# A perceiver layer on one core: a new order between attention and experts, with the low part of the normalised rows made by GpSimd

## The chip, the cores and the metric

The kernel runs on one core of a Trainium2 chip. The metric is the device time of one execution in microseconds (us). The engines of the core are TensorE (PE in the profile, its weight loads PEld), VectorE (DVE), ScalarE (ACT), GpSimd (POOL) and SyncE (SP), which issues all DMAs here.

## The reference

One layer over 256 tokens of width 1024, with three residual blocks, each behind a layernorm:

```python
x = x + xattn(layernorm(x), ctx_2048, mask)       # softmax over masked rows of a context of 25088
x = x + attn(layernorm(x), Wqa, Wqb, Wkva, Wkvb, Wout)   # 16 heads, causal, rotary part of 64
x = x + ffn(layernorm(x), gate_w, w1, b1, ...)    # 8 experts, top 2, plus a shared expert
# ffn: logits = xt @ gate_w; top_p, top_i = top_k(softmax(logits), 2)
#   each expert takes at most 40 tokens per choice, in order of the tokens
#   (positions by cumsum of the one-hot); y = gelu(buf @ w1 + b1) @ w2 + b2 + gelu(buf @ wd) @ wu
#   out = sum over choices of tok * keep * w
#       + 0.2 * (gelu(xt @ sw1 + sb1) @ sw2 + sb2 + gelu(xt @ swd) @ swu)
```

All tensors are float32.

## The kernel before

Each engine runs its own list of instructions, written out by hand in the order in which they are to go; between engines there are only semaphores. A `wait_ge` holds the whole list of its engine. The 256 tokens lie as two tiles of 128 partitions (`NT` = 2) by 1024 columns, in `x_sb`, which also carries the residual.

Many matmuls are done in two parts: a float32 value is copied by ScalarE into a rounded high part (`hi`), VectorE subtracts it from the value for the low part (`lo`), and TensorE multiplies hi by hi, hi by lo and lo by hi. This holds for the Wout rows and attention outputs, for the expert weights (`half(e, n)` on each engine: one half weight tile of 128x2048, L517 on ScalarE, L806 on VectorE), for the normalised rows `fN` (`fN_s`) and for their transposes `fT` (`hT_s`).

The stages in order: context attention (`ps` L1022 is its last matmul), layernorm 1 with its transposes (`layernorm_turn(1)`, L959), the low-rank projections (L1034, L1040, L1045), 16 heads, each with a share of Wout (`head_out`, L1128, sums in banks 0 to 3 of PSUM over all heads, bank 2t + a for tile t and half a). Then comes the stage of the change:

- VectorE adds the four banks to `x_sb` (L778), zeroes `gate_swd` (L858), takes statistics of both tiles (L613, L616, L618); ScalarE takes the square root of both variances (L429); VectorE normalises the tiles (L622).
- TensorE transposes them (L959); ScalarE and VectorE drain the transposes from PSUM into `fT` (L434, L628). ScalarE makes the high part of the rows for both tiles at once (L560), VectorE the low part (L870); the same for the transposes (L564, L874).
- TensorE computes the gate logits and the first layer of the shared adapter in one run (L1270); ScalarE copies the logits (L569, `logT`), TensorE turns them (L1274), and VectorE and ScalarE make softmax, top 2 and one-hot (L878 to L899, with the exponential L573).
- TensorE does the first half tile of the shared expert, `half(0, 0)` (L1224), then three small matmuls for the positions of the tokens in their experts' lists (L1281 to L1283). VectorE makes the selection `sel` from them (L903, L906).
- TensorE gathers the rows of all experts as a product of `fN_s` and `sel`, in 8 steps (L1152), drained by ScalarE (L578) and VectorE (L918) in turn, turns the selection (L1294), and the loop over the experts begins (36 half tiles in each round).

SyncE loads the gate weights once `x2_ready` is at 4 and `gate_zeroed` is set, and the expert weights into a ring of six slots, each again once the low part of the half before it in the slot is made. GpSimd has no list of its own. The clock of TensorE is granted by the chip, at 2.4 or 1.2 GHz (1.00 and 0.50 in the profile).

Of the kernel before, what the change touches and what calls it, by code (L numbers as in the profile page):

```python
# [23 lines left out]
F32 = mybir.dt.float32  # L24
# [19 lines left out]
H = 16  # L44
# [5 lines left out]
E = 8  # L50
TOPK = 2
CAP = int(TOK * 1.25 / E)
SLOTS = TOPK * CAP
# [35 lines left out]
def build(nc, x, ctx, mask, Wqa, Wqb, Wkva, Wkvb, Wout, gate_w, w1, b1, w2, b2, wd, wu,  # L89
          sw1, sb1, sw2, sb2, swd, swu, consts, out):  # L90
    with ExitStack() as stack:
# [3 lines left out]
        def sem(name):  # L95
            return stack.enter_context(nc.semaphore(name))
# [195 lines left out]
        wout_hi_done, wout_lo_done = sem("wout_hi_done"), sem("wout_lo_done")  # L292
        wout_used = sem("wout_used")
        x2_ready = sem("x2_ready")
# [131 lines left out]
        def _(act):  # L426
            def layernorm_sd(n):
                act.wait_ge(ln_var_ready[n], 1)
                nc.scalar.activation(ln_sd[:, :], ln_var[:, :], ACT.Sqrt).then_inc(ln_sd_ready[n], 1)  # L429
# [126 lines left out]

            layernorm_sd(2)
            layernorm_drain(2, 1.0, fT)
            act.wait_ge(ln_h_ready[2], NT)
            nc.scalar.activation(fN_s[0], fN, ACT.Copy).then_inc(fN_hi_done, 1)  # L560
            act.wait_ge(lnT_act[2], NT)
            act.wait_ge(lnT_dve[2], NT)
            for t in range(NT):
                nc.scalar.activation(hT_s[0][:, :, t * P:(t + 1) * P], fT[:, :, t * P:(t + 1) * P], ACT.Copy)\  # L564
                    .then_inc(norm_hi, 1)
            act.sem_inc(gelu_done, 1)
            half(0, 0)
            act.wait_ge(gate_ps, 1)
            nc.scalar.activation(logT, ps[0:E, 4, 0:TOK], ACT.Copy).then_inc(logT_ready, 1)  # L569
            half(0, 1)  # L570
            act.wait_ge(g_neg_ready, 1)
# [29 lines left out]
        def _(dve):  # L601
# [146 lines left out]
            for s in range(H + 4):  # L748
# [17 lines left out]
                if 0 <= s - 3 < H:  # L766
# [6 lines left out]
                                            ALU.subtract).then_inc(wout_lo_done, 1)  # L773
            dve.wait_ge(wout_used, H)
            for t in range(NT):
                for a in range(2):
                    xs = x_sb[:, t, a * HALF:(a + 1) * HALF]
                    last = nc.vector.tensor_tensor(xs, xs, ps[:, 2 * t + a, :], ALU.add)  # L778
                    last.then_inc(x2_ready, 1)
            dve.wait_ge(x2_ready, NT * 2)  # L780

# [20 lines left out]
            def half(e, n):  # L802
# [39 lines left out]
                if n == COMBINE + 5:  # L842
                    add_expert(e, (2, 3))
                    dve.wait_ge(comb_added, 4 * e + 4)
# [12 lines left out]

            nc.vector.memset(gate_swd, 0.0).then_inc(gate_zeroed, 1)  # L858
# [3 lines left out]
            layernorm(2, fN)  # L862
            nc.vector.memset(ga_st[3 * AR:3 * AR + 2, :].bitcast(F32), 1.0)
            nc.vector.memset(gs[AR:AR + 1, :], 1.0)
            nc.vector.memset(ct_e[:, :].bitcast(F32), 0.0)
            nc.vector.memset(y_all[:, NT * E * SLOTS:4 * HALF].bitcast(F32), 0.0)
            nc.vector.memset(tok_w_e[:, :], 0.0)
            layernorm_drain(2, 1.0, fT)
            dve.wait_ge(fN_hi_done, 1)
            nc.vector.tensor_tensor(fN_s[1], fN, fN_s[0].bitcast(F32), ALU.subtract).then_inc(fN_lo_done, 1)  # L870
            dve.wait_ge(norm_hi, NT)
            for t in range(NT):
                at = (slice(None), slice(None), slice(t * P, (t + 1) * P))
                nc.vector.tensor_tensor(hT_s[1][at], fT[at], hT_s[0][at].bitcast(F32), ALU.subtract).then_inc(norm_lo, 1)  # L874
            dve.wait_ge(b1T_ready, 1)
            half(0, 0)
            dve.wait_ge(log_ps, 1)
            link(nc.vector.tensor_reduce(g_max[:, :], ps[:, 7, 0:NT * E].rearrange("p (t e) -> p t e", t=NT), X, ALU.max))  # L878
# [20 lines left out]
            link(nc.vector.tensor_scalar(far[:, :, :], flat, -1000.0, 1000.0, ALU.mult, ALU.add))  # L899
            half(0, 1)  # L900

            dve.wait_ge(pos_ps, 1)
            link(nc.vector.tensor_tensor(slot[:, :, :], far[:, :, :],  # L903
                                         ps[:, 2, 0:NT * E * TOPK].rearrange("p (t n) -> p t n", t=NT), ALU.add))
            for t in range(NT):
                nc.vector.tensor_tensor(sel[:, t, :].rearrange("p (n s) -> p n s", s=CAP),  # L906
                                               cst[:, C_I40:C_I40 + CAP].unsqueeze(1).broadcast_to([P, E * TOPK, CAP]),
                                               slot[:, t, :].unsqueeze(2).broadcast_to([P, E * TOPK, CAP]), ALU.is_equal)\
                    .then_inc(sel_ready, 1)
            for t in range(NT):  # L910
# [5 lines left out]
            for c in range(NC):  # L916
                dve.wait_ge(gather_ps, c + 1)
                nc.vector.tensor_copy(xs_all[:, c, GROUP:2 * GROUP], ps[:, 2 * (c % 2) + 1, 0:GROUP]).then_inc(all_dve, 1)  # L918
            expert_rows_lo(0)
            half(0, 2)  # L920
            dve.wait_ge(combT_ready, 4)

# [24 lines left out]


        @block.tensor
        def _(pe):  # L950
            mm, turn = nc.tensor.matmul, nc.tensor.transpose

            def layernorm_turn(n, hN=hN):
                for t in range(NT):
                    pe.wait_ge(ln_h_ready[n], t + 1)
                    for a in range(2):
                        for c in range(4):
                            cc = 4 * a + c
                            last = turn(ps[:, 2 * t + a, c * P:(c + 1) * P], hN[:, t, cc * P:(cc + 1) * P], ident)  # L959
                        last.then_inc(lnT_ps[n], 1)  # L960
                pe.wait_ge(lnT_act[n], NT)
                pe.wait_ge(lnT_dve[n], NT)

# [64 lines left out]


            layernorm_turn(1)  # L1030
            pe.wait_ge(wq_in, 32)
# [109 lines left out]

            pe.sem_inc(w_used, SPLIT)

            def gather(c):
# [32 lines left out]
            def half(e, n):  # L1177
# [67 lines left out]
                for q in range(STEPS):  # L1245
                    if n == FIRST_HALF["w1", q] + 2:
# [4 lines left out]
                        last.then_inc(a_turned, 1)  # L1251
                if n == COMBINE:
                    pe.wait_ge(sgelu_done, e + 1)
                    combine(e, (0, 1))
# [23 lines left out]
            half(0, 0)  # L1278
            pe.wait_ge(onehot_ready, 1)
            n = E * TOPK  # L1280
            mm(ps[:, 2, 0:n], upperb[:, :], onehotb[:, 0, :], start=True, stop=True)  # L1281
            mm(ps[:, 2, n:2 * n], onesb[:, :], onehotb[:, 0, :], start=True, stop=False)
            mm(ps[:, 2, n:2 * n], upperb[:, :], onehotb[:, 1, :], start=False, stop=True).then_inc(pos_ps, 1)  # L1283
            pe.wait_ge(sel_ready, NT)
            pe.wait_ge(fN_lo_done, 1)
            for c in range(NC):
# [75 lines left out]
```

## Time and profile before

| | |
|---|---|
| median of 3 runs | 1253.68 us (1252.59 to 1258.39) |
| the profiled execution | 1252.57 us, its span 1250.8 us |
| TensorE busy | 1178.7 us, 94% |
| VectorE busy | 932.6 us, 75% |
| ScalarE busy | 808.8 us, 65% |
| GpSimd busy | 0.2 us |
| mean granted clock of TensorE | 0.986 |

Busy shares are means over stages that have different limits. The chain of work that ended last is followed back from the last instruction, at each step to what released it; a piece of it is a start, a duration and what ran. In a row of the timeline a bracket gives the idle time of the engine ahead of the instruction and what ended it.

### The profile page before, as it was taken

Reading aid. Unit: us, or ns where it says so; the run is one execution under the profiler, and the core shown is the slowest. Engines: PE = TensorE matmul, PEld = TensorE weight load, DVE = VectorE, ACT = ScalarE, POOL = GpSimd, SP = SyncE. Lnnn points to the kernel's source line nnn. Section 1 sums busy time; section 2 is a strip of 40 time slices with the busy share of each in tenths; the row PEclk is TensorE's granted clock in tenths of the full one; section 3 lists DMA queues with packets and bytes.
Section 4 is the critical chain, followed back from the end, with each engine's and each line's share of the span. In section 5 each row is a group of like instructions: output and inputs, shape, how many; then the busy total and the mean of one; then the engine's idle time right before and its main releaser. Section 6 shows DMA issues by size and latency. Waiting matters only on the chain.

```text
span 1250.8 us, 19640 instructions
## 1 busy us (share of the span) xinstructions
PE 1178.7 (94%) x7362; PEld 930.8 (74%) x7362; DVE 932.6 (75%) x954; ACT 808.8 (65%) x1002; POOL 0.2 (0%) x4
## 2 busy tenths in 40 slices
PE   4997999977999999999999999999999999999998
PEld 3446577757877877887778788877877787788775
DVE  4213344456799879978996998799789969996995
ACT  1110343325878678868876886878588867877792
POOL 0000000000000000000000000000000000000000
PEclk9997999999999999999999999999999999999998
DMA  7506000072799989989998999899989989998990
GB/s 260 234 1 269 0 1 1 1 216 81 269 334 373 320 288 347 367 288 310 360 354 272 339 365 349 266 347 362 318 296 335 372 272 330 355 351 283 333 361 35
DMA packets 206991, 331.89 MB, mean 265 GB/s; under 512 B 15722, under 2 KB 165565, under 8 KB 206190
## 3 DMA queue, kind: packets, MB, share of 16 engines
q1 hardware_dynamic: 206958, 331.44, 77.3%
q8 instruction: 22, 0.36, 0.1%
q14 instruction: 11, 0.09, 0.0%
HBM read 330.36 MB, written 1.05 MB: 265 GB/s over the span
## 4 chain that ended last, share of the span: by engine, by line
PE 70%; ACT 10%; DVE 10%; issue 8%; DMA 1%; SPq 0%; DVEq 0%; ACTq 0%
PE ps L1211 12%; PE ps L1200 9%; PE ps L1241 7%; PE ps L1205 7%; PE ps L1224 7%; PE ps L1216 6%; ACT w_hi L517 6%; DVE w_lo L806 5%; PE ps L1128 4%; PE ps L1022 2%; PE ps L993 2%; ACT late L550 2%; PE ps L1100 1%; DVE x_sb L799 1%; PE ps L1068 1%
## 5 line engine op out<-in xcount | busy, mean ns | idle before, releaser
L806 DVE TENSOR_TENSOR w_lo<-raw,w_hi 128x2048 fp32r<-128x2048 f32 x288 | 655.4, 2287 | 115.4 <-ACT w_hi L517 115.1
L517 ACT ACTIVATE w_hi<-raw 128x2048 fp32r<-128x2048 f32 x288 | 541.1, 1907 | 80.1 <-PE ps L1241 25.6
L1200 PE MATMUL ps<-xs_hl,w_hi 128*128 128x160 f32 x2048 | 325.2, 255 | 0.0
L1200 PEld LDWEIGHTS ps<-xs_hl,w_hi 128*128 128x128 f32 x2048 | 316.2, 189 | 5.3
L1205 PE MATMUL ps<-w_lo,xs_hl 128*80 128x256 f32 x1024 | 293.7, 287 | 12.9 <-DVE w_lo L806 12.9
L1205 PEld LDWEIGHTS ps<-w_lo,xs_hl 128*80 128x80 f32 x1024 | 154.6, 151 | 28.9 <-DVE w_lo L806 24.6
L1211 PE MATMUL ps<-w_hi,hid_hi 128*80 128x512 f32 x512 | 162.3, 398 | 9.0 <-DVE hid_lo L822 9.0
L1211 PE MATMUL ps<-w_hi,hid_lo 128*80 128x512 f32 x512 | 160.0, 393 | 0.0
L1216 PE MATMUL ps<-w_lo,hid_hi 128*80 128x512 f32 x512 | 139.1, 393 | 0.0
L550 ACT ACTIVATE late<-late,b_e 128x80 f32<-128x80 f32 x256 | 71.8, 353 | 86.5 <-DVE late L819 86.5
L1216 PEld LDWEIGHTS ps<-w_lo,hid_hi 128*80 128x80 f32 x512 | 75.6, 148 | 42.9
L1211 PEld LDWEIGHTS ps<-w_hi,hid_lo 128*80 128x80 f32 x512 | 75.6, 148 | 42.1
L1211 PEld LDWEIGHTS ps<-w_hi,hid_hi 128*80 128x80 f32 x512 | 68.0, 149 | 35.1 <-issue 9.0
L752 DVE TENSOR_REDUCE s_max<-ps 128x1 f32<-128x128 f32 x16 | 4.7, 292 | 49.2 <-PE ps L1101 49.2
L544 ACT ACTIVATE late<-ps 80x512 f32<-80x512 f32 x64 | 37.1, 579 | 6.1 <-PE ps L1200 6.1
L819 DVE TENSOR_TENSOR late<-late,ps 128x320 f32<-128x320 f32 x64 | 30.8, 481 | 8.5 <-PE ps L1250 8.5
L1224 PE MATMUL ps<-hT_hi,w_hi 128*128 128x256 f32 x256 | 36.2, 284 | 0.4 <-DVE hT_lo L874 0.4
L1224 PE MATMUL ps<-hT_hi,w_lo 128*128 128x256 f32 x256 | 36.0, 283 | 0.0
L1224 PE MATMUL ps<-hT_lo,w_hi 128*128 128x256 f32 x256 | 35.9, 283 | 0.0
L1241 PE MATMUL ps<-w_hi,shid_hi 128*128 128x512 f32 x128 | 34.4, 390 | 0.0
L1224 PEld LDWEIGHTS ps<-hT_hi,w_hi 128*128 128x128 f32 x256 | 33.3, 191 | 1.3 <-DVE hT_lo L874 0.5
L1241 PE MATMUL ps<-w_hi,shid_lo 128*128 128x512 f32 x128 | 34.2, 389 | 0.0
(233 smaller groups left out, 1272.3 us busy)
## 6 DMA issues: line engine op xcount, KB each, us to landing
raw<-in_L_ffn_w_dram SPq DMA_DIRECT2D x256, 1024.0 KB, 6.6
raw<-in_L_ffn_sw_dram SPq DMA_DIRECT2D x32, 1024.0 KB, 7.7
ring<-in_L_attn_Wout_dram SPq DMA_DIRECT2D x4, 2048.0 KB, 15.2
ring<-in_ctx_dram SPq DMA_DIRECT2D x2, 2048.0 KB, 9.3
ring<-in_L_attn_Wkvb_dram SPq DMA_DIRECT2D x1, 4096.0 KB, 24.0
ring<-in_L_attn_Wqb_dram SPq DMA_DIRECT2D x1, 3072.0 KB, 17.6
late<-in_L_ffn_wu_dram SPq DMA_DIRECT2D x24, 128.0 KB
arena<-in_L_attn_Wkva_dram SPq DMA_DIRECT2D x1, 1280.0 KB, 16.4
```

Of the source, the lines that this page charges most:

```text
L517: nc.scalar.activation(w_s[0][:, n % SPLIT, :], raw[:, n % RAW, :], ACT.Copy).then_inc(w_hi_done, 1)
L544: nc.scalar.activation(a_sb, ps[0:SLOTS, 2, :], ACT.Copy).then_inc(a_copied, 1)
L550: last = nc.scalar.activation(hid[:, j, :], hid[:, j, :], ACT.Gelu, bias=b1_e[:, 4 * k + j:4 * k + j + 1])
L806: nc.vector.tensor_tensor(w_s[1][:, n % SPLIT, :], raw[:, n % RAW, :], w_s[0][:, n % SPLIT, :].bitcast(F32), ALU.subtract).then_inc(w_lo_d ...
L819: nc.vector.tensor_tensor(hid, hid, turned, ALU.add).then_inc(turned_added, 1)
L1128: last = mm(ps[:, 2 * t + a, :], attn_s[part][:, g % 2, t * P:(t + 1) * P], wout_s[wpart][:, g % 2, a * HALF:(a + 1) * HALF], start=(g == ...
L1200: last = mm(two_parts[:, x, j].rearrange("p h s -> p (h s)"), hi[:, c, j * P:(j + 1) * P], xs_hl[:, c].rearrange("p h s -> p (h s)"), star ...
L1205: mm(ps[0:SLOTS, 2, x * TOK:(x + 1) * TOK], xs_hl[:, i // 2, 0, :], lo[:, i // 2, :], start=(i == 0), stop=(i == 2 * NC - 2))
L1211: mm(ps[0:SLOTS, 4 + a, :], hid_s[part][:, k % 2, 2 * x + j, :], hi[:, j, a * HALF:(a + 1) * HALF], start=(k == 0 and x == 0 and j == 0 an ...
L1216: last = mm(ps[0:SLOTS, 4 + a, :], hid_s[0][:, k % 2, 2 * x + j, :], lo[:, j, a * HALF:(a + 1) * HALF], start=False, stop=False)
L1224: last = mm(ps[:, 6 + x, j * TOK:(j + 1) * TOK], w[:, c, j * P:(j + 1) * P], hT_s[act_part][:, c, :], start=(c == 0 and act_part == 0 and ...
L1241: last = mm(ps[:, S_BANKS[r], :], shid_s[part][:, 2 * x + j, (r // 2) * P:(r // 2 + 1) * P], w[:, j, (r % 2) * HALF:(r % 2 + 1) * HALF], s ...
```

## The change

- Behind the last head TensorE signals tile 0's Wout sums (`wout_tile`) ahead of tile 1's, and VectorE goes tile by tile: residual, statistics and normal form of tile 0 around those of tile 1. ScalarE takes the root tile by tile.
- ScalarE's first weight copy `half(0, 0)` goes ahead of the roots, `half(0, 1)` ahead of the copy of the logits; drains and high parts go tile by tile. All drains but one are ScalarE's.
- GpSimd makes the low part of the rows, tile by tile, and four memsets that VectorE made; VectorE waits for them (`pads_set`) ahead of `ct_e`, TensorE ahead of the first combine.
- On VectorE the low part of weight half 1 goes behind the selection, that of half 0 between the low parts of the transposes, and the token weights behind half 2.
- The three position matmuls go into the shared half (`positions()`), ahead of its last 8 matmuls.
- `fill` adds matmuls on constants whose result nothing reads: 17 ahead of the transposes of layernorm 1; 8, 3 and 2 ahead of, between and behind those of layernorm 2.

The diff, cut to its core:

```diff
 # ScalarE
-            layernorm_sd(2)
-            layernorm_drain(2, 1.0, fT)
-            act.wait_ge(ln_h_ready[2], NT)
-            nc.scalar.activation(fN_s[0], fN, ACT.Copy).then_inc(fN_hi_done, 1)
-            act.wait_ge(lnT_act[2], NT)
-            act.wait_ge(lnT_dve[2], NT)
-            for t in range(NT):
+            def drain(t, a):
+                act.wait_ge(lnT_ps[2], 2 * t + a + 1)
+                nc.scalar.activation(fT[:, 4 * a:4 * a + 4, t * P:(t + 1) * P],
+                                     ps[:, 2 * t + a, :].rearrange("p (c q) -> p c q", c=4), ACT.Copy).then_inc(lnT_act[2], 1)
+            def tokens_hi(t):
                 nc.scalar.activation(hT_s[0][:, :, t * P:(t + 1) * P], fT[:, :, t * P:(t + 1) * P], ACT.Copy)\
                     .then_inc(norm_hi, 1)
+            def rows_of_tile_hi(t):
+                act.wait_ge(ln_h_ready[2], t + 1)
+                nc.scalar.activation(fN_s[0][:, t, :], fN[:, t, :], ACT.Copy).then_inc(fN_hi_done, 1)
             act.sem_inc(gelu_done, 1)
+            act.wait_ge(wout_used, H)
             half(0, 0)
+            for t in range(NT):
+                act.wait_ge(ln_var_ready[2], t + 1)
+                nc.scalar.activation(ln_sd[:, t:t + 1], ln_var[:, t:t + 1], ACT.Sqrt).then_inc(ln_sd_ready[2], 1)
+            drain(0, 0)
+            drain(0, 1)
+            act.wait_ge(lnT_act[2], 2)
+            tokens_hi(0)
+            rows_of_tile_hi(0)
+            drain(1, 0)
+            act.wait_ge(lnT_act[2], 3)
+            act.wait_ge(lnT_dve[2], 1)
+            tokens_hi(1)
+            rows_of_tile_hi(1)
+            half(0, 1)
             act.wait_ge(gate_ps, 1)
             nc.scalar.activation(logT, ps[0:E, 4, 0:TOK], ACT.Copy).then_inc(logT_ready, 1)
-            half(0, 1)
 # VectorE
+            dve.wait_ge(wout_tile, 1)
+            residual(0)
+            tile_stats(0)
+            dve.wait_ge(wout_used, H)
+            residual(1)
+            nc.vector.memset(gate_swd[:, :, E:AR], 0.0).then_inc(gate_zeroed, 1)
+            tile_normal(0)
+            tile_stats(1)
+            tile_normal(1)
...
+            nc.vector.memset(tok_w_e[:, :], 0.0)
+            tokens_lo(0)
+            dve.wait_ge(lnT_ps[2], 4)
+            nc.vector.tensor_scalar(fT[:, 4:8, P:2 * P], ps[:, 3, :].rearrange("p (c q) -> p c q", c=4), 1.0, None, ALU.mult)\
+                .then_inc(lnT_dve[2], 1)
             dve.wait_ge(b1T_ready, 1)
             half(0, 0)
+            tokens_lo(1)
             dve.wait_ge(log_ps, 1)
...
-            half(0, 1)
-
             dve.wait_ge(pos_ps, 1)
...
+            half(0, 1)
             for c in range(NC):
                 dve.wait_ge(gather_ps, c + 1)
 # GpSimd
+        @block.gpsimd
+        def _(pool):
+            pool.wait_ge(wout_used, H)
+            pool.wait_ge(x2_ready, NT * 2)
+            for t in range(NT):
+                pool.wait_ge(fN_hi_done, t + 1)
+                nc.gpsimd.tensor_tensor(fN_s[1][:, t, :], fN[:, t, :], fN_s[0][:, t, :].bitcast(F32), ALU.subtract)\
+                    .then_inc(fN_lo_done, 1)
+                pool.wait_ge(fN_lo_done, t + 1)
+            nc.gpsimd.memset(ct_e[:, :].bitcast(F32), 0.0).then_inc(pads_set, 1)
...
 # TensorE
+            def fill(bank, count):
+                for _ in range(count):
+                    mm(ps[:, bank, 0:TOK], cst[:, 0:P], b1T[:, 0:TOK], start=True, stop=True)
             def layernorm_turn(n, hN=hN):
                 for t in range(NT):
+                    if n == 2:
+                        fill(6, 3 if t else 8)
                     pe.wait_ge(ln_h_ready[n], t + 1)
...
+                if n == 2:
+                    fill(6, 2)
+                    pe.wait_ge(lnT_act[n], 3)
+                    pe.wait_ge(lnT_dve[n], 1)
...
+            fill(4, 17)
             layernorm_turn(1)
...
                 for t in range(NT):
+                    if g == H - 1 and t == 1:
+                        last.then_inc(wout_tile, 1)
...
                             if w is lo:
                                 pe.wait_ge(w_lo_done, NHALF * e + n + 1)
+                                if j == 1 and isinstance(e, int) and e == 0 and n == 0:
+                                    positions()
...
             pe.wait_ge(sel_ready, NT)
-            pe.wait_ge(fN_lo_done, 1)
+            pe.wait_ge(fN_lo_done, NT)
             for c in range(NC):
                 gather(c)
```

## Rows read from the trace of the kernel before

**Rows 1.** The page: span, busy time of each engine, two costly groups.

```profile
span 1250.8 us, 19640 instructions
PE 1178.7 (94%) x7362; PEld 930.8 (74%) x7362; DVE 932.6 (75%) x954; ACT 808.8 (65%) x1002; POOL 0.2 (0%) x4
...
L806 DVE TENSOR_TENSOR w_lo<-raw,w_hi 128x2048 fp32r<-128x2048 f32 x288 | 655.4, 2287 | 115.4 <-ACT w_hi L517 115.1
L517 ACT ACTIVATE w_hi<-raw 128x2048 fp32r<-128x2048 f32 x288 | 541.1, 1907 | 80.1 <-PE ps L1241 25.6
```

**Rows 2.** Windows: length, busy time (count) by engine, granted clock, DMA share, GB/s.

```profile
93.50:94.00 0.50, 0.04 (x1) 0.00 (x0) 0.42 (x1) 0.00 (x0) 0.00 (x0) 1.00 0.00 0
...
96.50:97.00 0.50, 0.00 (x0) 0.00 (x0) 0.50 (x2) 0.00 (x0) 0.00 (x0) 0.59 0.00 0
...
110.00:110.50 0.50, 0.50 (x3) 0.44 (x2) 0.00 (x0) 0.00 (x0) 0.00 (x0) 0.76 1.01 418
...
277.50:278.00 0.50, 0.00 (x0) 0.00 (x0) 0.50 (x2) 0.00 (x0) 0.00 (x0) 0.50 1.08 125
...
284.00:284.50 0.50, 0.00 (x0) 0.00 (x0) 0.50 (x1) 0.50 (x1) 0.00 (x0) 0.68 0.00 0
...
295.00:299.00 4.00, 1.39 (x15) 1.25 (x13) 3.90 (x10) 0.00 (x0) 0.00 (x0) 1.00 0.44 179
```

**Rows 3.** Timeline around the second layernorm: start, duration, engine, line, operation.

```profile
101.41 1.53 DVE L622 TENSOR_SCALAR h<-x_sb,ln_mv,ln_rs 128x1024 f32<-128x1024 f32 x2
...
102.28 3.67 PE L959 MATMUL ps<-cst,h 128*128 128x128 f32 x16 [8.74 <-DVE h L622]
...
106.79 8.85 PE L1034 MATMUL ps<-h,ring 128*128 128x256 f32 x32 [0.83 <-issue]
...
115.47 7.07 PE L1040 MATMUL ps<-h,arena 128*128 128x256 f32 x32
```

**Rows 4.** Chain that ended last, between attention and experts: start, duration, what.

```profile
272.79 2.48 DVE x_sb L778 x4
...
275.85 2.42 DVE ln_st L613 x4
...
285.40 2.29 DVE w_lo L870
...
292.64 0.62 ACT g_exp L573 x4
...
295.74 2.29 DVE w_lo L806
...
298.17 1.57 DVE y_all L906 x2
...
299.78 9.67 PE ps L1152 x64
...
318.27 5.80 PE ps L1224 x48
```

**Rows 5.** Timeline of the same stretch.

```profile
268.38 1.28 ACT L429 ACT_TABLE_LOAD   x1
...
270.77 0.62 PE L1128 MATMUL ps<-wout_lo,attn_hi 128*128 128x512 f32 x2
...
279.25 1.54 DVE L622 TENSOR_SCALAR late<-x_sb,ln_mv,ln_rs 128x1024 f32<-128x1024 f32 x2
...
281.26 0.60 ACT L434 ACTIVATE late<-ps 128x512 f32<-128x512 f32 x1 [2.25 <-PE ps L959]
...
282.46 0.06 DVE L867 MEMSET tok_w_e<- 128x2 f32 x1
...
284.62 3.64 PE L1270 MATMUL ps<-late 128*64 128x256 f32 x16 [0.83 <-issue]
...
316.49 4.49 DVE L806 TENSOR_TENSOR w_lo<-raw,w_hi 128x2048 fp32r<-128x2048 f32 x2 [0.96 <-ACT w_hi L517]
```

**Rows 6.** GpSimd's lines.

```profile
L1349 POOL MEMSET const-bfloat16-1.0<- 128x1 bf16 x1 | 0.1, 101 | 0.0
```

More of the change, by code:

```diff
@@ L292, in build @@
         wout_hi_done, wout_lo_done = sem("wout_hi_done"), sem("wout_lo_done")
-        wout_used = sem("wout_used")
+        wout_used, wout_tile = sem("wout_used"), sem("wout_tile")
+        pads_set = sem("pads_set")
         x2_ready = sem("x2_ready")
@@ L773, in _, with residual, tile_stats, tile_normal @@
                                             ALU.subtract).then_inc(wout_lo_done, 1)
-            dve.wait_ge(wout_used, H)
-            for t in range(NT):
+            def residual(t):
                 for a in range(2):
                     xs = x_sb[:, t, a * HALF:(a + 1) * HALF]
-                    last = nc.vector.tensor_tensor(xs, xs, ps[:, 2 * t + a, :], ALU.add)
-                    last.then_inc(x2_ready, 1)
-            dve.wait_ge(x2_ready, NT * 2)
+                    nc.vector.tensor_tensor(xs, xs, ps[:, 2 * t + a, :], ALU.add).then_inc(x2_ready, 1)
+            def tile_stats(t):
+                dve.wait_ge(x2_ready, 2 * t + 2)
+                for a in range(2):
+                    last = nc.vector.bn_stats(ln_st[:, t, a, :], x_sb[:, t, a * HALF:(a + 1) * HALF])
+                link(last)
+                link(nc.vector.bn_aggr(ln_mv[:, t, :], ln_st[:, t, :, :].rearrange("p a s -> p (a s)")))
+                nc.vector.tensor_scalar(ln_var[:, t:t + 1], ln_mv[:, t, 1:2], EPS, None, ALU.add).then_inc(ln_var_ready[2], 1)
+            def tile_normal(t):
+                dve.wait_ge(ln_sd_ready[2], t + 1)
+                link(nc.vector.reciprocal(ln_rs[:, t:t + 1], ln_sd[:, t:t + 1]))
+                nc.vector.tensor_scalar(fN[:, t, :], x_sb[:, t, :], ln_mv[:, t, 0:1], ln_rs[:, t:t + 1],
+                                        ALU.subtract, ALU.mult).then_inc(ln_h_ready[2], 1)
+            dve.wait_ge(wout_tile, 1)
[7 more added lines that the diff above has]
+            tile_normal(1)
             def expert_rows_lo(e):
@@ L843, in half @@
                     add_expert(e, (2, 3))
+                    dve.wait_ge(pads_set, 4)
                     dve.wait_ge(comb_added, 4 * e + 4)
@@ L855, in add_shared @@
                                                    op0=ALU.mult, op1=ALU.add).then_inc(sh_added, 1)
-            nc.vector.memset(gate_swd, 0.0).then_inc(gate_zeroed, 1)
             dve.sem_inc(parts_added, 1)
@@ L861, in _, with tokens_lo @@
             dve.sem_inc(hid_ready, 1)
[L862 to L872, printed above, removed]
+            def tokens_lo(t):
+                dve.wait_ge(norm_hi, t + 1)
                 at = (slice(None), slice(None), slice(t * P, (t + 1) * P))
                 nc.vector.tensor_tensor(hT_s[1][at], fT[at], hT_s[0][at].bitcast(F32), ALU.subtract).then_inc(norm_lo, 1)
+            nc.vector.memset(tok_w_e[:, :], 0.0)
[3 more added lines that the diff above has]
+                .then_inc(lnT_dve[2], 1)
             dve.wait_ge(b1T_ready, 1)
             half(0, 0)
+            tokens_lo(1)
             dve.wait_ge(log_ps, 1)
@@ L909, in _ @@
                     .then_inc(sel_ready, 1)
+            half(0, 1)
+            for c in range(NC):
+                dve.wait_ge(gather_ps, c + 1)
+                nc.vector.tensor_copy(xs_all[:, c, GROUP:2 * GROUP], ps[:, 2 * (c % 2) + 1, 0:GROUP]).then_inc(all_dve, 1)
+            expert_rows_lo(0)
+            half(0, 2)
             for t in range(NT):
@@ L915, in _ @@
                                                in1=tok_w1[:, t, :], op0=ALU.mult, op1=ALU.add)
[L916 to L920, printed above, removed]
             dve.wait_ge(combT_ready, 4)
@@ L946, in _ @@
                                                op0=ALU.mult, op1=ALU.add).then_inc(out_ready, 1)
+        @block.gpsimd
[8 more added lines that the diff above has]
+            nc.gpsimd.memset(ct_e[:, :].bitcast(F32), 0.0).then_inc(pads_set, 1)
+            pool.wait_ge(pads_set, 1)
+            nc.gpsimd.memset(y_all[:, NT * E * SLOTS:4 * HALF].bitcast(F32), 0.0).then_inc(pads_set, 1)
+            pool.wait_ge(pads_set, 2)
+            nc.gpsimd.memset(ga_st[3 * AR:3 * AR + 2, :].bitcast(F32), 1.0).then_inc(pads_set, 1)
+            pool.wait_ge(pads_set, 3)
+            nc.gpsimd.memset(gs[AR:AR + 1, :], 1.0).then_inc(pads_set, 1)
         @block.tensor
@@ L960, in layernorm_turn @@
                         last.then_inc(lnT_ps[n], 1)
-                pe.wait_ge(lnT_act[n], NT)
-                pe.wait_ge(lnT_dve[n], NT)
+                if n == 2:
+                    fill(6, 2)
+                    pe.wait_ge(lnT_act[n], 3)
+                    pe.wait_ge(lnT_dve[n], 1)
+                else:
+                    pe.wait_ge(lnT_act[n], NT)
+                    pe.wait_ge(lnT_dve[n], NT)
             pe.sem_inc(pair_done, 1)
@@ L1142, in _, with positions @@
             pe.sem_inc(w_used, SPLIT)
+            def positions():
+                pe.wait_ge(onehot_ready, 1)
+                n = E * TOPK
+                mm(ps[:, 2, 0:n], upperb[:, :], onehotb[:, 0, :], start=True, stop=True)
+                mm(ps[:, 2, n:2 * n], onesb[:, :], onehotb[:, 0, :], start=True, stop=False)
+                mm(ps[:, 2, n:2 * n], upperb[:, :], onehotb[:, 1, :], start=False, stop=True).then_inc(pos_ps, 1)
             def gather(c):
@@ L1252, in half @@
                 if n == COMBINE:
+                    pe.wait_ge(pads_set, 4)
                     pe.wait_ge(sgelu_done, e + 1)
@@ L1278, in _ @@
             half(0, 0)
[L1279 to L1283, printed above, removed]
             pe.wait_ge(sel_ready, NT)
-            pe.wait_ge(fN_lo_done, 1)
+            pe.wait_ge(fN_lo_done, NT)
             for c in range(NC):
```

## The prediction

> **What bounds the kernel now.** I read the page's head first. One execution spans 1250.8 us, TensorE is busy in 94% of it, and GpSimd does nothing after four tiny memsets [rows 1]. A reader should not conclude that TensorE bounds every stage. The change touches two short stretches, so each was read by itself, in the chain of work that ended last, then in the timeline, then in narrow windows with the granted clock.
>
> First stretch, ahead of the second layernorm: the last context matmul ends at 93.54 (TensorE is busy 0.04 us of the window from 93.5). VectorE then makes the residual and the statistics, and the 16 transposes start at 102.28. In this gap the granted clock falls from 1.00 to 0.50 between 96.5 and 97, and is back only at 110.2 [rows 2]. So the transposes and the first projection run at 1.2 GHz instead of 2.4 [rows 3].
>
> Second stretch, between attention and experts: the chain leaves TensorE at 272.79 and goes through VectorE and ScalarE to 299.78, when the gather of the expert rows starts [rows 4]. TensorE sets the time again behind the gather. In these 27 us each us by which the gather starts earlier is a us of the kernel, because everything behind it (64 gather matmuls, turns, adapter, expert loop) waits for it in order, and nothing in the loop waits for a clock or a date outside. Here too the clock falls, at 277.5, and returns at 284.3 [rows 2].
>
> **First part: 17 fill matmuls ahead of the second layernorm.** Each is two passes of 128x256; 32 such passes take 7.07 us at full clock [rows 3], so 17 fills take 34 x 0.221 = 7.5 us. They run from 93.54 to 101.05 and are over before the transposes can start at 102.28; nothing waits for bank 4 then. If the clock stays at 1.00, the transposes take 1.84 instead of 3.67 us (VectorE has finished the second tile at 101.41 + 1.53 = 102.94 and does not hold them), and the projection takes the 7.07 of the next 32 passes instead of 8.85 [rows 3]. Together 1.83 + 1.78 = 3.6 us. The projection weights landed long before: the DMA engines move nothing in the windows around 94 [rows 2]. Above, the gain cannot be more; below, it is nothing if the clock falls anyway. I take 3.6. The gap that is left is 1.2 us, while a window from 295 to 299 shows TensorE busy for only 1.39 of 4 us at a clock of 1.00 [rows 2].
>
> **Second part: the new order.** I follow each engine in the old trace's time.
>
> VectorE adds tile 0 when its last Wout pair ends, 270.77 + 0.62 = 271.39 [rows 5], instead of at 272.79. Four residual adds take 2.48 and four bn_stats 2.42 [rows 4], so tile 0 is added at 272.65 and its variance is ready at 274.4 (1.21 of bn_stats; of the 0.98 between the last of them at 278.27 and the normal form at 279.25 [rows 4, 5], which holds four small steps, half). Tile 1 is added by 275.7, 0.4 later than before; the gate weights' DMAs, first in SyncE's queue, wait for that and for a smaller memset, so they start near 276, as before, and their user starts only 1.2 us earlier than it did.
>
> ScalarE turns the first weight half at 272.8, a copy of 2048 columns, 1.91 [rows 1], then loads the square root's table, 1.28 [rows 5]. The old trace has that load ahead of its wait, straight behind the previous copy; now a weight copy stands before it, so it lies on the path: the root is at 276.3. VectorE normalises tile 0 (a reciprocal, some 0.2, and half of 1.54 [rows 5]) by 277.3, instead of 280.0. Then come the statistics of tile 1, 1.6, its root, 0.2, and its normal form: 280.2, instead of 280.8.
>
> TensorE fills for 3.5 us to 276.3, turns tile 0 at 277.3, fills, and turns tile 1 by 281.2. No gap is over 1.4, so I take the clock as 1.00 throughout; the old trace had 0.50 here to 284.3 [rows 2].
>
> ScalarE is the long queue: root 1 (279.2), two drains of 0.60 [rows 5], hi tokens and hi rows of tile 0 (half of 1.91 each), a drain: 283.1. The hi tokens of tile 0 are there at 281.45, so VectorE makes their low part (half of 2.29 [rows 1]) by 282.6 and the other drain, about 0.7, by 283.3. The gate matmuls start at 283.4, against 284.62, and take 3.5 (3.64 before, partly at half clock [rows 5]): 286.9. ScalarE copies tile 1 twice and the next weight half: 283.4 + 3.8 = 287.3. Then come logT, some 0.4, and the table of the exponential, 1.28 as for the root [rows 5]: exponentials at 288.95, against 292.64 [rows 4].
>
> VectorE meanwhile makes the low part of the weight half, 283.35 to 285.65, its two bias copies, and the low tokens of tile 1 by 287.15; its maximum is out at 288.4, hidden by the table load. From the exponentials to the end of the one-hot steps the old chain stands, 292.64 to 295.74 [rows 4], 3.1: now 292.05. TensorE starts the shared half at 288.0 (logits turned) and comes to the positions after 40 of 48 matmuls, 5.80 x 40/48 = 4.85 [rows 4]: 292.85, with the one-hot already there. The second low part, 2.29, which stood from 295.74 between one-hot and selection [rows 4], now stands behind it. Three small matmuls and the slot, 0.3 each by estimate, and the selection, 1.57 [rows 4]: the gather can start at 295.0, against 299.78. That is 4.8.
>
> What the moved low part hits: VectorE starts it at 295.0 and ends at 297.3, so its first drain of the gather is late. A gather step is 9.67 / 8 = 1.21 [rows 4]; the third, due at 297.4, needs the first drain, which ends at 297.3 + about 0.5 (320 columns, against 0.60 for 512 [rows 5]). Cost 0.4. The token weights, some 0.6, moved behind the third half, fall into the 0.96 for which VectorE waits there for ScalarE's next copy [rows 5]; without it they would cost their 0.6. Net 4.4.
>
> **GpSimd.** The low rows, 2.29 us of VectorE at 285.4 [rows 4], leave VectorE. What GpSimd takes for 128x1024 the trace does not show. From below, VectorE's own pace: 1.15. The nearest rows of GpSimd are its memsets, 0.10 of one column [rows 6], against 0.06 on VectorE [rows 5], 1.7 times: I take 1.15 x 1.7 = 1.9. From above only the need bounds it: the rows are there at 282.45 and 285.4 and wanted at 295.0, so up to 6.2 each it is free. The four pad memsets follow on GpSimd; their first reader comes nine weight halves later, so they cost nothing, and with that cover gone some 2 us.
>
> Whether VectorE and GpSimd hinder each other the trace cannot show either, since GpSimd is idle in it. From below, 0. From above, each of VectorE's subtractions waits for a whole GpSimd instruction. I take the middle: tile 0's pass, 282.6 to 284.5, holds the weight half by 1.2, and VectorE then goes on ahead of tile 1's. The low tokens end at 288.35, the shared half starts 0.35 later, and so does the gather: 0.4.
>
> The Trainium skill, "SBUF — State Buffer", section "Who interferes with whom", says that a VectorE instruction with two inputs in SBUF contends with a GpSimd instruction that reads SBUF, and that whoever is first keeps the shared ports for its whole instruction. "GPSIMD Engine Reference", section 3.1, gives 4497 ns for a two-input pass of 2048 columns on GpSimd (2293 on VectorE, where this trace has 2287); estimated from that, a tile takes 2.25, the cost here 0.8 instead of 0.4, and the sum 1245.4 instead of 1245.0.
>
> **Sum.** 3.6 + 4.4 - 0.4 = 7.6 us. The profiled execution took 1252.57 us (span 1250.8 and 1.8 around it): 1245.0. The median of the runs shown is 1253.68, 1.1 above; that is inside the range.
>
> **Rivals.** (a) The engines do not hinder each other: 1244.6. For it: nothing in the trace speaks against.
>
> (b) GpSimd goes first twice. Its second pass, 286.8 to 288.7, then stands ahead of the low tokens, which end at 289.9. The shared half starts at 289.9 instead of 288.0, and all behind it, exponentials included: gain 7.6 - 1.5 = 6.1, 1246.5. TensorE then stands from 286.9 to 289.9 with one small turn. In the old trace the clock fell 3.0 us after TensorE had stopped at 93.54 and 4.7 us after it had stopped at 272.79; with 2.6 of 4 us idle, from 295 on, it did not [rows 2]. If it falls, the half runs at 0.50 for about 4 us, as before 284.3, and loses 2 more: 1248.5; with a slower GpSimd up to 1250. This is where the skill's rule just named would lead if the waiting engine is served first; no run shows it yet. The small memsets cannot do it.
>
> (c) The first fills do not keep the clock: no 3.6, 1248.6. Against: 1.2 us is a short gap.
>
> (d) Slower: GpSimd's pass is so slow that the gather waits for the low rows. It decides from 6.2 us a tile; no gain is left at some 10 (282.45 + 20.4 against 295.0 + 7.6), and the kernel is 0.5% slower from 13, 1259. That is over ten times VectorE's pace for a plain subtraction.
>
> **Chances.** A measurement here tells about 0.5%, 6.3 us, from no change. Forecast 0.38, (a) 0.23, (b) 0.23, (c) 0.07, (d) 0.05, others 0.04. Forecast and (a) lie 1.3 and 1.7 us beyond the bound, so a fifth of them may be read as no change; (b) and (c) are mostly within it. Faster 0.53, same 0.40, slower 0.07. The range goes from 1243.0 (half a us more on each stretch than counted) to 1250.0, the dear end of (b) and past (c); it leaves out (d).
>
> **What would show it.** Right: granted clock 1.00 from 94 to 112, the first projection 3.6 earlier; no 0.50 from 273 on; root 0 right behind a table load; logT before 288 less 3.6; one selection straight behind pos; the gather 8 earlier than 299.78; GpSimd passes of 1.2 to 2.5 us, done 5 us before the gather. Wrong: subtractions of VectorE that start late or last longer while GpSimd works, a gap of 3 us ahead of the shared half with a fallen clock, a gather that waits for fN_lo, or loop rounds that have become longer.

## The result and the profile after

The changed kernel took 1249.6 us (median of 11 executions, 1248.78 to 1250.12 but for one of 1253.5), the kernel before, on the same chips, 1253.88 us. The ratio is 0.9965, 95% interval 0.9955 to 0.9974: 4.3 us faster by the medians, where 7.6 (1245.0 us) had been forecast. The time lies inside the range, but only because the range was drawn up to 1250.0 for rival (b); the size of the gain does not fit. It is 0.35%, under the 0.5% that was taken as the bound between faster and same.

The page of the changed kernel, as in [rows 1]:

```profile
span 1247.5 us, 19786 instructions
PE 1188.4 (95%) x7422; PEld 939.0 (75%) x7422; DVE 932.3 (75%) x950; ACT 810.0 (65%) x1005; POOL 7.8 (1%) x10
```

Line numbers have moved: the transposes of a layernorm are now L1024, the first projection L1105, the weight halves' low part L849, the shared half L1307, the gather L1233. First the stretch ahead of the second layernorm, in windows (length, busy time by engine in the order PE, PEld, DVE, ACT, POOL, then granted clock, DMA share, GB/s), beside [rows 2]:

```profile
98.00:102.00 4.00, 3.77 (x18) 2.98 (x16) 3.59 (x10) 0.20 (x1) 0.00 (x0) 1.00 0.00 0
102.00:106.00 4.00, 2.69 (x20) 2.41 (x21) 2.52 (x4) 1.20 (x2) 0.00 (x0) 1.00 0.50 171
```

and in the chain that ended last (start, duration, what), beside [rows 3]:

```profile
102.47 1.55 PE ps L1024 x12
...
105.27 7.14 PE ps L1105 x32
```

The clock stays at 1.00, and the projection takes 7.14 us instead of 8.85. From the end of the context matmuls to the end of the projection it was 93.54 to 115.64, now it is 93.75 to 112.42: 3.4 us less.

Now the stretch between attention and experts, the timeline, beside [rows 5]:

```profile
277.97 1.23 DVE L908 TENSOR_TENSOR hT_lo<-late,hT_hi 128x1024 fp32r<-128x1024 f32 x1 [1.04 <-ACT hT_hi L566]
...
279.06 2.36 POOL L995 TENSOR_TENSOR w_lo<-late,w_hi 128x1024 fp32r<-128x1024 f32 x1 [278.62 <-ACT w_hi L572]
279.11 0.68 DVE L913 TENSOR_SCALAR late<-ps 128x512 f32<-128x512 f32 x1
279.71 3.85 DVE L849 TENSOR_TENSOR w_lo<-raw,w_hi 128x2048 fp32r<-128x2048 f32 x1
...
282.03 3.73 POOL L995 TENSOR_TENSOR w_lo<-late,w_hi 128x1024 fp32r<-128x1024 f32 x1 [0.62 <-ACT w_hi L572]
283.49 2.32 DVE L853 COPY b_e<-b1T 128x32 f32<-128x32 f32 x1
...
285.79 1.21 DVE L908 TENSOR_TENSOR hT_lo<-late,hT_hi 128x1024 fp32r<-128x1024 f32 x1
...
287.06 1.29 PE L1307 MATMUL ps<-hT_hi,w_hi 128*128 128x256 f32 x8 [2.77 <-DVE hT_lo L908]
...
295.62 0.56 PE L1233 MATMUL ps<-y_all,w_hi 128*128 128x320 f32 x2 [0.89 <-DVE y_all L945]
```

Read it by the ends. GpSimd's first pass ends at 281.42; VectorE's subtraction of the weight half, which takes 2.29 elsewhere, shows 3.85, because it is issued at 279.71 and gets its 2.1 us only behind that pass. GpSimd's second pass shows 3.73 for the same work, because it waits for the end of that subtraction (283.56). Then a copy of 32 columns, 0.17 us before, shows 2.32: it waits for the second pass (285.76). So the low tokens of tile 1 end at 287.0. The drain L913, which reads PSUM, runs 0.68 inside the first pass: it is not held.

TensorE stands almost idle in that time, and then pays for it. Windows:

```profile
283.50:287.00 3.50, 0.32 (x3) 0.20 (x2) 3.50 (x5) 1.74 (x3) 3.33 (x4) 1.00 0.00 0
...
288.00:291.00 3.00, 3.00 (x17) 3.00 (x16) 2.18 (x16) 1.61 (x2) 0.00 (x0) 0.51 0.62 156
291.00:292.00 1.00, 1.00 (x8) 1.00 (x8) 0.00 (x0) 0.00 (x0) 0.00 (x0) 0.77 0.92 348
```

The granted clock falls to 0.50 for 3.4 us in the shared half, so its first 40 matmuls, a piece of the chain beside the 5.80 for 48 of [rows 4], are long:

```profile
287.06 6.55 PE ps L1307 x40
```

From the end of the Wout matmuls to the gather the old kernel took 272.79 to 299.78, 26.99 us; this one 269.52 to 295.62, 26.10. The gather itself took 0.3 longer, as its first drain on VectorE is late. Of 4.4 net, 0.6 had come by the end of the gather.

### The profile page after: what moved, and what is told of

Same layout as the page of the kernel before. It is cut to its first block, busy times and chain, and to the rows that moved or that the text cites. A ratio compares the mean times of both kernels' runs of the same rounds, so it can differ in the third digit from the quotient of the medians.

```text
span 1247.5 us, 19786 instructions
## 1 busy us (share of the span) xinstructions
PE 1188.4 (95%) x7422; PEld 939.0 (75%) x7422; DVE 932.3 (75%) x950; ACT 810.0 (65%) x1005; POOL 7.8 (1%) x10
## 4 chain that ended last, share of the span: by engine, by line
PE 70%; ACT 11%; DVE 9%; issue 8%; DMA 1%; DVEq 0%; SPq 0%; ACTq 0%
PE ps L1292 12%; PE ps L1281 9%; PE ps L1307 7%; PE ps L1324 7%; PE ps L1286 7%; PE ps L1297 6%; ACT w_hi L518 6%; DVE w_lo L849 4%; PE ps L1201 4%; PE ps L1092 2%; PE ps L1063 2%; ACT late L551 2%; PE ps L1171 1%; DVE x_sb L842 1%; PE ps L1139 1%
## 5 line engine op out<-in xcount | busy, mean ns | idle before, releaser
L849 DVE TENSOR_TENSOR w_lo<-raw,w_hi 128x2048 fp32r<-128x2048 f32 x288 | 656.9, 2293 | 114.8 <-ACT w_hi L518 114.6
L1307 PE MATMUL ps<-hT_hi,w_hi 128*128 128x256 f32 x256 | 36.3, 284 | 2.8 <-DVE hT_lo L908 2.8
L1307 PE MATMUL ps<-hT_lo,w_hi 128*128 128x256 f32 x256 | 36.7, 287 | 0.0
L1307 PE MATMUL ps<-hT_hi,w_lo 128*128 128x256 f32 x256 | 36.7, 287 | 0.0
L1307 PEld LDWEIGHTS ps<-hT_hi,w_hi 128*128 128x128 f32 x256 | 33.3, 191 | 3.7 <-DVE hT_lo L908 2.9
## 6 DMA issues: line engine op xcount, KB each, us to landing
ring<-in_L_attn_Wqb_dram SPq DMA_DIRECT2D x1, 3072.0 KB, 17.5
```

Source lines behind the costliest of these rows:

```text
L849: nc.vector.tensor_tensor(w_s[1][:, n % SPLIT, :], raw[:, n % RAW, :], w_s[0][:, n % SPLIT, :].bitcast(F32), ALU.subtract).then_inc(w_lo_d ...
```

## The experiments

Each kernel was timed beside the kernel before on the same chip. All start from the changed kernel unless it is said otherwise. Ratios are to the kernel before, with the 95% interval. In the twelve profiles the context attention, which no edit touches, ends anywhere from 93.05 to 95.23 us, so between profiles lengths of a stretch are compared and not dates.

**The low rows on VectorE.** `rows_lo_of(t)` is GpSimd's subtraction of tile t made by VectorE: one tile's where VectorE waits for the exponentials, the other ahead of its wait for the positions:

```diff
             nc.vector.tensor_scalar(g_neg[:, :], g_max[:, :], -1.0, None, ALU.mult).then_inc(g_neg_ready, 1)
+            rows_lo_of(0)
...
             link(nc.vector.tensor_scalar(far[:, :, :], flat, -1000.0, 1000.0, ALU.mult, ALU.add))
+            rows_lo_of(1)
 # GpSimd
-                nc.gpsimd.tensor_tensor(fN_s[1][:, t, :], fN[:, t, :], fN_s[0][:, t, :].bitcast(F32), ALU.subtract)\
```

> The low rows go back to VectorE, one tile where it waits for the exponentials and one where it waits for the positions; GpSimd makes only its memsets. If VectorE and GpSimd take turns at SBUF (the theory), the weight half's low part takes 2.3 us again instead of 3.85, the bias copy 0.2 instead of 2.3, the shared half starts 2.4 us earlier than in the changed kernel (some 17.5 us behind the last Wout matmul ends, against 17.5 + 2.4 of the first ones measured there less the clock), the clock stays at 1.00 and 40 of its matmuls take 4.9 instead of 6.4: 3 to 4 us under the changed kernel, 1245.5 to 1246.5. If the late tokens come from the new order of VectorE's list itself (rival), the subtraction of 3.85 and the copy of 2.3 stay and the time stays within 1 us of 1249.6.

Measured: 1246.26 us, ratio 0.9936 (0.9922 to 0.9950): 3.3 us under the changed kernel, and its interval lies clear of that one's. The timeline:

```profile
280.93 2.28 DVE L849 TENSOR_TENSOR w_lo<-raw,w_hi 128x2048 fp32r<-128x2048 f32 x1
...
283.13 0.18 DVE L853 COPY b_e<-b1T 128x32 f32<-128x32 f32 x1
...
285.45 1.21 PE L1310 MATMUL ps<-hT_hi,w_hi 128*128 128x256 f32 x8
...
285.84 1.22 DVE L912 TENSOR_TENSOR w_lo<-late,w_hi 128x1024 fp32r<-128x1024 f32 x1
...
292.57 0.56 PE L1236 MATMUL ps<-y_all,w_hi 128*128 128x320 f32 x2 [0.95 <-DVE y_all L952]
```

Subtraction and copy (L849, L853) have their old lengths, and the gather starts 21.8 us behind the last Wout matmul (270.73), against 26.1. The shared half starts at 14.7 behind Wout, not 17.5, and the granted clock is 1.00 in every window from 280 to 300. By the medians 3.3 of these 4.3 us arrive at the end. The work that GpSimd was to take off VectorE fitted into two gaps of VectorE's own.

**GpSimd only writes.** Zeros instead of the low rows, so the low part of the gathered rows is left out:

```diff
-                nc.gpsimd.tensor_tensor(fN_s[1][:, t, :], fN[:, t, :], fN_s[0][:, t, :].bitcast(F32), ALU.subtract)\
-                    .then_inc(fN_lo_done, 1)
+                nc.gpsimd.memset(fN_s[1][:, t, :].bitcast(F32), 0.0).then_inc(fN_lo_done, 1)
```

> GpSimd writes zeros where it made the low rows, so the low part of the gathered rows is left out; its list, waits and places stay. If only GpSimd's reading of SBUF holds VectorE's two-input subtractions, the weight half's low part takes 2.3 us again, the clock stays at 1.00 and the time is 3 to 4 us under the changed kernel, 1245.5 to 1246.5. If any GpSimd work in SBUF holds VectorE (rival), the subtraction stays over 3 us and the time near 1249.

Measured: 1246.55 us, ratio 0.9937 (0.9923 to 0.9951).

```profile
280.07 0.95 POOL L995 MEMSET w_lo<- 128x1024 f32 x1 [279.63 <-ACT w_hi L572]
...
280.75 2.28 DVE L849 TENSOR_TENSOR w_lo<-raw,w_hi 128x2048 fp32r<-128x2048 f32 x1
...
283.04 1.01 DVE L854 COPY b_e<-b1T 128x4 f32<-128x4 f32 x1
283.05 0.97 POOL L995 MEMSET w_lo<- 128x1024 f32 x1 [2.03 <-ACT w_hi L572]
283.11 1.22 DVE L908 TENSOR_TENSOR hT_lo<-late,hT_hi 128x1024 fp32r<-128x1024 f32 x1
```

Beside GpSimd's writes the two-input subtractions take as long as alone: L849 overlaps the first write by only 0.27 us, but L908 runs beside nearly the whole second one in 1.22. So what held the subtractions in the change is GpSimd's reading. A copy of four columns with one SBUF input shows 1.01 beside a write, so copies can be held by writing too; here it cost nothing, as L908 behind it ended at 284.33 all the same.

**GpSimd later.** The same passes, behind the low tokens:

```diff
             pool.wait_ge(x2_ready, NT * 2)
+            pool.wait_ge(norm_lo, NT)
```

> GpSimd makes the low rows as in the change, but waits until the low tokens of both tiles are there. If turn-taking is the cause, the weight half's low part takes 2.3 us, the low tokens come 2.4 us earlier, the clock stays; the two passes, 2.3 us each, now lie beside the one-hot chain and end some 3 us before the gather; VectorE's small steps with SBUF inputs may be held by up to one pass: 1246 to 1248.5. If the mere use of GpSimd for the rows is too slow (rival), the gather waits for the second pass and the time is 1249 or more.

Measured: 1245.27 us (5 executions, 1244.72 to 1248.11), ratio 0.9932 (0.9919 to 0.9946), a little better than expected.

```profile
285.03 4.91 POOL L996 TENSOR_TENSOR w_lo<-late,w_hi 128x1024 fp32r<-128x1024 f32 x2 [284.60 <-DVE hT_lo L908]
...
286.05 1.40 DVE L920 TENSOR_SCALAR g_neg<-g_max 128x2 f32<-128x2 f32 x1
...
288.13 0.17 DVE L922 RECIPROCAL g_inv<-g_sum 128x2 f32<-128x2 f32 x1 [0.68 <-ACT g_exp L595]
288.33 1.77 DVE L924 TENSOR_SCALAR probs<-g_exp,g_inv 128x8 f32<-128x8 f32 x2
...
292.20 0.17 PE L1222 MATMUL ps<-onehotb,upperb 128*128 128x16 bf16 x1 [1.41 <-DVE onehotb L939]
```

Unhindered, a pass takes some 2.4 us. Two steps of 2 and 8 columns on VectorE (L920, L924) are held until the pass beside them ends, while a reciprocal of 2 columns (L922) runs in 0.17 beside the second pass. The positions wait 1.4 us for the one-hot. In this profile the gather starts 23.3 us behind Wout, 2.8 earlier than in the change; it is the longest of the five executions (1248.11). The time is not told apart from the first experiment's. By the medians one wait on GpSimd is worth 4 us to the change as it was made.

**No first fills.**

```diff
-            fill(4, 17)
```

> The changed kernel without the 17 fills ahead of the second layernorm. If they give what the traces show, 3.4 us (transposes and first projection at 1.00 instead of 0.50), the time is 3.4 us over the changed kernel, 1253, so the new order by itself is worth only some 0.5 to 1 us over the kernel before. If the gain of the change is the new order's (rival), the time stays near 1250.

Measured: 1253.78 us, ratio 0.9997 (0.9987 to 1.0007). The fills carry the whole gain of the change; its order with GpSimd's passes gives nothing by itself. The profile shows why: the gather starts 0.8 us sooner behind Wout, itself takes 0.3 longer, and the stretch behind it 0.6 longer. The difference to the change is 4.2 us, 0.8 more than expected.

**The first fills alone**, in the kernel before:

```diff
+            for _ in range(17):
+                mm(ps[:, 4, 0:TOK], cst[:, 0:P], b1T[:, 0:TOK], start=True, stop=True)
             layernorm_turn(1)
```

> The kernel before with the 17 fills ahead of the second layernorm and nothing else. If the two parts of the change add up, 3.4 us under the kernel before, 1250.4, which leaves 0.8 us for the new order as it was made. If the fills help only together with the new order (rival), no change, 1253.8.

Measured: 1251.55 us, ratio 0.9982 (0.9971 to 0.9993): 2.3 us, neither 3.4 nor none. The executions lie apart, from 1248.89 to 1254.76: the five up to 1250.35 have a mean granted clock of 0.990 to 0.992, the six above 1251 one of 0.989, so in these more of the clock was lost. In the profiled one (1249.11) the clock held ahead of the projection, which took 7.14.

**The fills without a gap, alone**, ten of 512 columns in the kernel before:

```diff
+            for _ in range(10):
+                mm(ps[:, 4, :], cst[:, 0:P], cst[:, 0:HALF], start=True, stop=True)
             layernorm_turn(1)
```

> The kernel before with ten fills of 512 columns (8.6 us) ahead of the second layernorm, which end when the transposes can start, in place of the 17 of 256 (7.3 us) that leave 1.5 us idle. With the 17, 11 executions lay from 1248.9 to 1254.8, six of them above 1251. If that spread is a clock that falls in some executions because of the idle time that is left, the runs now lie together at 1249.5 to 1250.5, all some 3.5 us under the kernel before. If the idle time is not what matters (rival), the spread and the median of 1251.5 stay.

Measured: 1252.6 us, from 1251.04 to 1254.27, ratio 0.9991 (0.9980 to 1.0002). The expectation fell: a spread of 3.2 us stayed, and the gain is not told apart from none. In the profiled execution the clock ahead of the projection held (7.14 again), though the longer fills held the transposes back: from the end of the context matmuls to the end of the projection it took 19.09 us, against 18.67 with the 17 fills. But the clock fell behind the gap ahead of the gather, where it had held in the kernel before. Windows of that execution:

```profile
294.00:296.00 2.00, 0.00 (x0) 0.00 (x0) 1.97 (x4) 0.00 (x0) 0.00 (x0) 1.00 0.00 0
296.00:298.00 2.00, 1.36 (x8) 1.36 (x9) 1.22 (x5) 0.00 (x0) 0.00 (x0) 0.95 0.70 182
298.00:300.00 2.00, 2.00 (x9) 2.00 (x9) 0.49 (x1) 0.44 (x1) 0.00 (x0) 0.50 0.84 346
```

and its chain at the gather:

```profile
296.64 11.21 PE ps L1154 x64
```

The gather took 11.21 us, against 9.67 in [rows 4] and 9.66 in the profile of the 17 fills alone, though the idle time ahead of it is the same, 3.40 against 3.39. The old order leaves this gap, which kept the clock in two profiles and lost it in this one; the new order has 0.9.

The clock also falls at a place that no edit here touches. In the last expert, 48 matmuls (L1241 in the kernel before) take 11.10 us in the kernel before and 11.09 in the changed one, but 12.74 in this profile, where the clock is 0.70 from 1222 to 1224 and 0.50 from 1224 to 1226; they take 12.3 to 12.7 in seven of the twelve profiles. TensorE was busy without a pause there, with eight matmuls on 33 rows just ahead. The three together, 0.4, 1.5 and 1.6, are the 3.5 us between this profile and that of the 17 fills.

In the profiles the parts of the change add up: fills 3.4, the new order nothing, the change 3.3. The medians, 2.3 and 0.1 against 4.3, do not. A clock that is lost in some executions and not in others, at the gather or in the last expert, would explain that; where it was lost in the executions without a profile is not shown.

**A bridge over the gap ahead of the shared half.** Six fills of 256 columns behind the turned logits:

```diff
             last.then_inc(log_ps, 1)
+            fill(6, 6)
             pe.wait_ge(norm_lo, NT)
```

> Six more fill matmuls between the turned logits and the shared half, 2.6 us, in the gap in which TensorE stood for 2.8. The collision of GpSimd and VectorE stays: the low tokens as late as in the changed kernel. If the lost clock costs what the first 40 matmuls of the shared half show, 6.4 against 4.9 us, the time falls by 1.5 us, to 1248. If the clock in this stretch doesn't matter (rival: the one-hot or the rows are the later wait), it stays at 1249.6.

Measured: 1291.69 us, ratio 1.0293 (1.0275 to 1.0311): 42 us over the changed kernel. In its stretch the bridge did its work, 40 matmuls in 5.06 us, but each round of the expert loop became longer. Its page, the row for instruction loads (blocks, MB, share of the DMA engines):

```profile
q8 instruction: 76, 1.25, 0.4%
```

and its waits (who waited for what: us in total, times, longest):

```profile
PE ps L1281 <- issue: 27.6, 6, 4.8
```

The other kernels up to here load 22 instruction blocks, 0.36 MB. Here there are 54 more, nine for each of six returns of the loop; TensorE stands up to 4.8 us at each of them, and then the clock falls: 0.50 from 432.8 to 439 behind the first. A round takes some 123 us instead of 116.5.

**The bridge with a list of the old length**, three fills of 512 columns there, and 14 instead of 17 ahead of the second layernorm:

```diff
-            fill(4, 17)
+            fill(4, 14)
...
+            for _ in range(3):
+                mm(ps[:, 6, :], cst[:, 0:P], cst[:, 0:HALF], start=True, stop=True)
             pe.wait_ge(norm_lo, NT)
```

> The bridge again (three fills of 512 columns, 2.6 us, between the turned logits and the shared half) with three fewer of the 17 fills, so that TensorE's list is as long as in the changed kernel ahead of the expert loop. If the stall of 4.8 us a round in the longer list came from where the loop lies in it, the rounds take 116.4 us again and the time is 1.5 us under the changed kernel, 1248 (the clock of the shared half). If it came from filling in this gap itself (rival), the rounds stay at 122 and the time at 1290.

Measured: 1251.11 us, ratio 0.9977 (0.9968 to 0.9986). The stall is gone, with 22 blocks again. In its stretch the bridge gives what was expected, though the tokens are as late as before. The chain at the shared half:

```profile
289.35 5.05 PE ps L1307 x40
```

1.5 us less than 6.55: so the fallen clock, and not the late tokens alone, made the shared half long. The whole time does not show this gain. The three fills taken from the other place cost more: in the profiled execution the clock falls there and the projection takes 9.02; the last expert, 12.71 instead of 11.09, costs another 1.6. A window of it:

```profile
102.00:104.00 2.00, 2.00 (x14) 2.00 (x13) 1.15 (x2) 0.65 (x2) 0.00 (x0) 0.64 0.56 86
```

**Six tiny fills more** at the second layernorm, of 16 columns, and no bridge:

```diff
             fill(4, 17)
+            for _ in range(6):
+                mm(ps[:, 4, 0:16], cst[:, 0:P], b1T[:, 0:16], start=True, stop=True)
```

> The changed kernel with six more fills of 16 columns at the second layernorm, some 0.6 us of work in a gap of 1.4 us: twelve more matmul passes with their weight loads in TensorE's list, far from the loop. If the place of the loop in the list makes the stall, the rounds take 122 us and the time is about 1290. If it was the work ahead of the shared half (rival), the time stays at 1249.6.

Measured: 1292.81 us, ratio 1.0312 (1.0293 to 1.0331), 76 instruction blocks, six stalls of up to 5.0 us. The bridge with a list of the old length has none, and these fills, far from the bridge's gap, bring it back. So it is the loop's place in TensorE's list, not the work.

**Low rows on VectorE and fills without a gap**: the edit of the first experiment, and the ten fills of 512 columns in place of `fill(4, 17)`.

> The changed kernel with the low rows on VectorE, as in the first experiment, and with the ten fills of 512 columns. If both losses that were found add up, it is the fastest version: 1245 to 1246, 8 us under the kernel before, with no execution above 1248. If the longer fills hold back the transposes (rival), it is 0.5 to 1.5 us over the first experiment, 1247 to 1248.

Measured: 1247.58 us, from 1244.63 to 1248.09 (5 executions), ratio 0.9952 (0.9938 to 0.9965). It is not the fastest version. In its profiled execution (1245.99) the gather starts 21.8 us behind Wout, as in the first experiment, but the longer fills hold the transposes back a little: 19.00 us from the end of the context matmuls to the end of the projection, against 18.68. That is the rival's mechanism, at 0.3 us. The two shortest executions have a mean granted clock of 0.994, the three others 0.992; where these lost it, no profile shows.

Of the versions that compute the low rows, the first and the third experiment, 1246.26 and 1245.27 us, have intervals clear of both kernels'.

## Why the prediction was wrong

The step that failed is the GpSimd term: "tile 0's pass, 282.6 to 284.5, holds the weight half by 1.2, and VectorE then goes on ahead of tile 1's", priced at 0.4 us. VectorE did not go on ahead; it was held twice, and the gather came 3.5 us later than the forecast with the 0.4 in it, so the term was some 3.9. Without GpSimd's passes (first experiment) the gather started 4.3 us sooner.

- *The first fills*, 3.6 forecast, 3.4 in the profile: the mechanism was right. That the gain needs the clock in every execution was taken too lightly: with 14 fills instead of 17 it was lost in the profiled one. Rival (c) is not excluded by a short gap.
- *The new order up to the gate* came as forecast. From the last Wout matmul: root of tile 0 at 3.5 forecast, 3.4 measured (272.96 - 269.52), with the table load behind the weight copy as foreseen; tile 1 normalised at 7.4 and 7.4; gate matmuls at 10.6 and 10.4; logT at 14.5 and 14.1.
- *GpSimd's pass* was put at 1.9, between 1.15 and 6.2; it takes 2.36 to 2.45. This alone was small. The wrong choice was the middle of the turn-taking, one hold instead of all. GpSimd was served first twice: behind VectorE's subtraction the waiting second pass went ahead of VectorE's next copy. Low tokens forecast at 15.6, measured at 17.5; shared half 15.6 and 17.5: 2.0 us.
- *The clock in the shared half*, "I take the clock as 1.00 throughout", failed with it: TensorE stood 3.5 us with 0.3 of work, and 40 matmuls took 6.55 instead of 4.85, of which the bridge got back 1.5. Positions forecast at 20.4, gather at 22.6; measured 23.9 and 26.1. The two losses, 2.0 and 1.5, are the 3.5.
- *Small terms*: the gather's late drain, 0.4 forecast, 0.3 measured; the token weights behind half 2 cost nothing that the chain shows.
- Rival (b), named with a chance of 0.23, is what happened, place by place: GpSimd first twice, late low tokens, a fallen clock in the shared half. Its 1248.5 was 1.1 too low.
- *The loop*: that "each us by which the gather starts earlier is a us of the kernel" did not quite hold; the changed kernel is 3.8 us ahead at the start of the loop and 3.3 at its end. A round takes 116.42 us in the three profiles of the old order and 116.48 to 116.53 in the seven of the new order without reloads. The new order has one more wait in each round, for `pads_set`, on TensorE and on VectorE; that this wait is the cause is not shown.

The Trainium skill, "SBUF — State Buffer", section "Who interferes with whom", says that a VectorE instruction with two SBUF inputs contends with a GpSimd instruction that reads SBUF but not with one that only writes, and that whoever holds the shared ports holds them for the whole instruction. The traces agree: L849 takes 3.85 instead of 2.28 beside a read, L908 1.22 beside a write as without one, and GpSimd's second pass waited for the whole subtraction, 3.73 instead of 2.36. This rule had been cited in the forecast and then given half its weight. A rule that says "the whole instruction" is to be priced as the whole instruction, on both engines, and followed to the engine that waits next.

## What to carry to other kernels

Moving elementwise work from VectorE to an idle GpSimd is no free offload: lay GpSimd's reads where VectorE has no SBUF work on the critical path, or put the work into VectorE's own waits, which here was as good. Price a new idle time of TensorE twice, once as the wait and once as the matmuls behind it at half clock, and don't take a clock that held in one trace as one that holds in all. Added instructions ahead of a long hand-written loop move the loop in its engine's list: compare the rounds and the instruction loads before and after.

## What the hardware showed that was not expected

Twelve matmul passes with their weight loads, 1.4 us of work outside the loop, cost 43 us: the loop of TensorE then loads nine more instruction blocks on each return (22 to 76 in all, 0.36 to 1.25 MB) and stalls for up to 5.0 us. With the bridge in a list of the old length it did not. The Trainium skill, "Runtime: NRT & Kernel Launch", section "Instruction fetch mechanics", says that TensorE holds 2048 instructions, refilled in blocks of 256 (16 KiB), and that a taken branch whose target lies outside the current window of two pages waits for a fetch. The runs agree with the block: 0.89 MB over 54 blocks is 16.5 KB each. They differ from the window of two pages: a round has 779 matmuls and as many weight loads, over six blocks of 256, and the changed kernel loads no block between 411 and 1128 us, from the first return of the loop to the last. That a loop which just fits eight blocks at one place lies over nine at another would explain the nine loads; it is argued, not shown, as the loop's length in instructions was not counted.

A step of 2 columns on VectorE (L920), 0.17 us by itself, took 1.40 beside a GpSimd pass, and a reciprocal of 2 columns took its 0.17: in these rows what is held goes by the kind of step, not by its size.

The clock can fall while TensorE is busy: in seven of twelve profiles it fell to about 0.50 in the last expert, at the end of a run of matmuls on 33 rows that left no gap.
